# Another order for every engine of a two-layer ternary FFN kernel, with the last eight steps written out call by call

## What was changed

- The ten written-out steps at the start become twelve, and all five engines get a new order in `step`, with some calls at another lag (`round_h`, `take_h`, `round_x0`, `take_x0`, `keep_x1` and two quarters of `second` one step earlier, weight loads partly later). `BANKS` is a new table to match.
- Steps 32 to 40 no longer come from `step`. Each engine has a `finish()` with its remaining calls in an order of their own, and `LAST_USERS` gives the order of the uses of each bank there.
- ACT made three magnitudes of each matrix and DVE one (15 and 5), and ACT all 20 roundings. Now ACT makes 17 magnitudes and 13 roundings, and DVE 3 magnitudes and 7 roundings.
- x1 of tiles 30 and 31 lives in the buffers of x. `residual1` of them waits for the last `cond0` and not for `residual2` of tiles 28 and 29.

```diff
-    LOOP_FROM, LOOP_TO, LAST = 10, TILES, TILES + 8
+    LOOP_FROM, LOOP_TO = 12, TILES
...
-    def schedule(eng, step):
+    def schedule(eng, step, finish):
         for i in range(LOOP_FROM):
             step(0, i)
         with eng.Fori(LOOP_FROM // 2, LOOP_TO // 2) as u:
             step(u, 0)
             step(u, 1)
-        for i in range(LOOP_TO, LAST + 1):
-            step(0, i)
+        finish()
...
+        MAGNITUDES = {"act": ((W1, 1), (W1, 0), (W1, 3), (W1, 2), (W2, 0), (W2, 2), (W2, 1), (W2, 3), (GATE, 0), (GATE, 2), (GATE, 3), (UP, 1), (UP, 2), (UP, 3), (DOWN, 1), (DOWN, 0), (DOWN, 2), ),
+                      "dve": ((GATE, 1), (UP, 0), (DOWN, 3), ),}
+        ROUNDINGS = {"act": ((W1, 1), (W1, 3), (W2, 2), (W2, 0), (W2, 3), (GATE, 0), (GATE, 2), (GATE, 1), (GATE, 3), (UP, 0), (UP, 3), (DOWN, 3), (DOWN, 2), ),
+                     "dve": ((W1, 0), (W1, 2), (W2, 1), (UP, 1), (UP, 2), (DOWN, 0), (DOWN, 1), ),}
...
+        def is_last(u, tile):
+
+            return isinstance(u, int) and tile >= TILES - 2
+
+        def x1_of(u, tile):
+
+            return x_sb[(tile + 1) % 2] if is_last(u, tile) else x1[tile % 2]
...
+            def round_weight(k, n):
+
+                dve.wait_ge(w_scaled, k + 1)
+                nc.vector.tensor_scalar(raw_part(k, n), raw_part(k, n), wcol[:, k, 2:3], MAGIC, ALU.mult, ALU.add)\
+                    .then_inc(w_rounded["dve"], 1)
...
-                if has(u, tile - 2):
+                if is_last(u, tile):
+                    dve.wait_ge(cond0_done, TILES)
+                elif has(u, tile - 2):
                     dve.wait_ge(y_ready, done(u, tile - 2, 1))
-                nc.vector.scalar_tensor_tensor(x1[par][:, :], bank("second")[:, :], c("d2", par),
+                nc.vector.scalar_tensor_tensor(x1_of(u, tile)[:, :], bank("second")[:, :], c("d2", par),
                                                xb[par][:, :], ALU.mult, ALU.add).then_inc(x1_ready, 1)
...
+            def finish():
...
+                cond1(0, 31)
+                turn_y(0, 29, 1)
+                had128(0, 30, 2)
+                had128(0, 30, 3)
+                down(0, 29, 0)
+                turn_x1(0, 31)
+                down(0, 29, 1)
+                gate(0, 31, 0)
+                down(0, 29, 2)
+                gate(0, 31, 1)
+                gate(0, 31, 2)
+                down(0, 29, 3)
+                up2(0, 31, 0)
+                gate(0, 31, 3)
+                turn_inter(0, 31, 0)
+                up2(0, 31, 1)
+                up2(0, 31, 2)
+                up2(0, 31, 3)
+                turn_inter(0, 31, 1)
+                had128(0, 31, 0)
+                turn_inter(0, 31, 2)
+                had128(0, 31, 1)
+                had128(0, 31, 2)
+                turn_inter(0, 31, 3)
+                had128(0, 31, 3)
+                turn_y(0, 30, 0)
+                turn_y(0, 30, 1)
+                down(0, 30, 0)
+                down(0, 30, 1)
+                down(0, 30, 2)
+                down(0, 30, 3)
+                turn_y(0, 31, 0)
+                turn_y(0, 31, 1)
+                down(0, 31, 0)
...
```

More of the change, by code:

```diff
@@ L186, in user_before @@
             if isinstance(u, int):
-                now, found = (tile + users[at][2], at), None
+                now, found, step_end = (tile + users[at][2], at), None, (LOOP_TO, 0)
+                if now >= step_end:
+                    last = LAST_SQUARES if users is SQUARES else next(last for last in LAST_USERS if (what, part, tile) in last)
+                    n = last.index((what, part, tile))
+                    if n:
+                        return last[n - 1]
+                    now = step_end
                 for n, (before, part_before, lag) in enumerate(users):
@@ L216, in adaln_ffn_kernel @@
         bias_made = sem("bias_made")
-        w_abs = sem("w_abs")
-        w_abs_last = sem("w_abs_last")
+        w_abs = {engine: sem(f"w_abs_{engine}") for engine in ("act", "dve")}
         w_total = sem("w_total")
@@ L222, in adaln_ffn_kernel @@
         w_scaled = sem("w_scaled")
-        w_rounded = sem("w_rounded")
+        w_rounded = {engine: sem(f"w_rounded_{engine}") for engine in ("act", "dve")}
         w_clipped = sem("w_clipped")
@@ new lines, in step @@
+                if first(u, i - 6):
+                    load_row("b2")
+                if has(u, i - 2):
+                    load_x(u, i - 2)
+                if has(u, i - 6):
+                    load_cw1(u, i - 6)
+                if has(u, i - 2):
+                    load_cw0(u, i - 2)
+                if first(u, i - 3):
+                    load_row("b1")
+                if has(u, i - 5):
+                    load_xb(u, i - 5)
+                if first(u, i - 1):
+                    load_raw(W2, 1)
@@ L428, in step @@
[L428 to L437, removed]
+            def finish():
+                load_cw0(0, 30)
+                load_cw0(0, 31)
+                load_cw1(0, 26)
+                load_xb(0, 27)
+                load_cw1(0, 27)
+                store_y(0, 23)
+                load_x(0, 30)
+                load_x(0, 31)
+                load_cw1(0, 28)
+                load_xb(0, 28)
+                store_y(0, 24)
+                load_cw1(0, 29)
+                store_y(0, 25)
+                load_xb(0, 29)
+                load_cw1(0, 30)
+                store_y(0, 26)
+                load_xb(0, 30)
+                store_y(0, 27)
+                load_cw1(0, 31)
+                load_xb(0, 31)
+                store_y(0, 28)
+                store_y(0, 29)
+                store_y(0, 30)
+                store_y(0, 31)
@@ L795, in step @@
             def step(u, i):
+                if first(u, i):
+                    magnitude(W1, 1)
+                    magnitude(W1, 0)
                 if first(u, i - 2):
-                    magnitude(UP, 0)
-                if first(u, i):
[L799 to L805, removed]
+                    round_weight(W2, 0)
@@ new lines, in step @@
+                if has(u, i - 5):
+                    silu_h(u, i - 5)
+                if has(u, i - 7):
+                    round_x1(u, i - 7)
+                if has(u, i - 5):
+                    gelu_h(u, i - 5)
+                if first(u, i - 2):
+                    magnitude(GATE, 2)
+                if has(u, i - 7):
+                    silu_gate(u, i - 7, 0)
+                if first(u, i - 1):
+                    round_weight(W1, 3)
+                if first(u, i - 4):
+                    round_weight(UP, 0)
@@ new lines, in step @@
+                if first(u, i - 2):
+                    magnitude(GATE, 3)
+                if has(u, i - 5):
+                    square_h(u, i - 5)
+                if first(u, i - 5):
+                    magnitude(DOWN, 1)
+                if first(u, i - 2):
+                    round_weight(W2, 3)
+                if first(u, i):
+                    magnitude(W1, 3)
+                if first(u, i - 5):
+                    magnitude(DOWN, 0)
+                if has(u, i - 7):
+                    silu_gate(u, i - 7, 1)
@@ L806, in step @@
+                if first(u, i - 2):
+                    round_weight(GATE, 0)
+                if first(u, i):
+                    magnitude(W1, 2)
+                if has(u, i - 7):
+                    silu_gate(u, i - 7, 2)
                 if first(u, i - 1):
                     magnitude(W2, 2)
[L808 to L838, removed]
+                if first(u, i - 6):
+                    round_weight(DOWN, 3)
@@ L857, in step @@
                 if has(u, i - 8):
-                    round_y(u, i - 8)
+                    take_y(u, i - 8, 1)
+                if first(u, i - 3):
+                    magnitude(UP, 2)
+                if has(u, i - 7):
+                    take_inter(u, i - 7, 1)
+                if first(u, i - 6):
+                    round_weight(DOWN, 2)
+                if has(u, i - 5):
+                    square_v(u, i - 5)
+                if first(u, i - 1):
+                    magnitude(W2, 1)
@@ new lines, in step @@
+                if first(u, i - 3):
+                    round_weight(GATE, 3)
+                if has(u, i - 7):
+                    take_inter(u, i - 7, 2)
+                if first(u, i - 2):
+                    round_weight(GATE, 2)
+                if has(u, i - 7):
+                    keep_low(u, i - 7, 0)
+                if first(u, i - 5):
+                    magnitude(DOWN, 2)
+                if first(u, i - 1):
+                    magnitude(W2, 3)
+                if first(u, i - 3):
+                    magnitude(UP, 3)
@@ new lines, in step @@
+                if first(u, i - 3):
+                    place(GATE, 1, 0)
+                if first(u, i - 4):
+                    place(GATE, 2, 1)
+                if first(u, i - 6):
+                    place(DOWN, 1, 0)
+                if has(u, i - 8):
+                    residual2(u, i - 8)
+                if first(u, i - 3):
```

(162 more changed lines are left out.)

1220 lines of the change are left out of this document (840 added, 380 removed), and 21 rows, old and new, of the table LAST_USERS.

## The computation

```python
def layer0(x, subjects, cond_w, bias, w1, b1, g, b, w2, b2):
    c = einsum('bct,bcd->bdt', x, cond_w[subjects]) + bias[subjects][:, :, None]
    h = gelu(silu(bitlinear158(c, w1, b1)))         # 512 -> 2048
    return bitlinear158(layer_norm(h, g, b), w2, b2)  # 2048 -> 512
def layer1(x, conditions, cond_w, w_gate, w_up, w_down):
    c = einsum('bct,bcd->bdt', x, cond_w[conditions])
    inter = silu(bitlinear(c, w_gate)) * bitlinear(c, w_up)   # 512 -> 2048, twice
    return einsum(act_quant(fwht(inter)), weight_quant(w_down))  # 2048 -> 512
def weight_quant(w):                    # over the whole matrix
    scale = 1.0 / clip(mean(abs(w)), 1e-5)
    return clip(round(w * scale), -1, 1) / scale
def act_quant(x):                       # by row, 8 bits
    scale = 127.0 / clip(max(abs(x), axis=-1), 1e-5)      # 128 in layer 1
    return clip(round(x * scale), -128, 127) / scale
x = x + layer0(x, ...)
x = x + layer1(x, ...)
```

## Baseline

| what | value |
|---|---|
| median of 3 runs | 1074.61 us (1074.56 to 1075.24) |
| profiled execution | 1075.66 us, span 1073.9 us |
| PE (TensorE matmul) busy | 939.6 us, 87% |
| DVE (VectorE) busy | 942.6 us, 88% |
| ACT (ScalarE) busy | 934.9 us, 87% |
| POOL (GpSimd) busy | 476.7 us, 44% |

### One profiled run, no edit

One profiled execution on the slowest core, in us unless ns is written; L12 is line 12 of the kernel. 1 busy time (PEld: TensorE's weight loads), 2 busy tenths in 40 slices (PEclk: granted clock), 3 DMA queues, 4 the chain that ended last, 5 costly groups with the idle time before them and its releaser, 6 DMA issues.

```text
span 1073.9 us, 19675 instructions
## 1 busy us (share of the span) xinstructions
PE 939.6 (87%) x5886; PEld 559.2 (52%) x5886; DVE 942.6 (88%) x960; ACT 934.9 (87%) x1076; POOL 476.7 (44%) x814
## 2 busy tenths in 40 slices
PE   1553599999999999999999999999999999998973
PEld 1441355555555555555555555555555555555541
DVE  2885679999999999999999999999999999998654
ACT  6986889999999999999999999999999999998541
POOL 0023436454454555555545454545555555544110
PEclk9976799999999999999999999999999999999986
DMA  9672000111010001000000011100110100000000
GB/s 360 242 282 108 2 23 24 33 33 34 33 32 32 32 32 32 31 31 12 30 29 25 32 32 32 32 32 32 32 32 32 32 32 22 22 12 20 11 10 10
DMA packets 32490, 52.27 MB, mean 49 GB/s; under 512 B 12228, under 2 KB 12484, under 8 KB 31044
## 3 DMA queue, kind: packets, MB, share of 16 engines
q1 hardware_dynamic: 32452, 51.79, 13.9%
HBM read 43.39 MB, written 8.39 MB: 48 GB/s over the span
## 4 chain that ended last, share of the span: by engine, by line
ACT 33%; issue 24%; PE 18%; POOL 8%; DVE 7%; ACTq 1%; POOLq 0%; DVEq 0%
PE pB L1455 6%; ACT arena L706 5%; ACT scratch L717 5%; ACT arena L757 4%; PE pB L1443 4%; DVE arena L1039 4%; ACT L710 4%; ACT arena L792 4%; PE pB L1378 3%; POOL col L515 2%; ACT hq_t L735 2%; PE pB L1407 2%; PE pB L1390 2%; ACT xq_t L701 2%; ACT arena L710 1%
## 5 line engine op out<-in xcount | busy, mean ns | idle before, releaser
L1390 PE MATMUL pB<-gate_up_t,xq_t 128*128 128x512 bf16 x1024 | 233.0, 381 | 2.3 <-DVE xq_t L1067 1.9
L1390 PEld LDWEIGHTS pB<-gate_up_t,xq_t 128*128 128x128 bf16 x1024 | 100.0, 98 | 125.1 <-DVE xq_t L1067 3.3
L1378 PE MATMUL pB<-ident,arena 128*128 128x128 f16 (+1 forms) x1520 | 144.2, 238 | 23.6 <-ACT arena L792 23.6
L1378 PEld LDWEIGHTS pB<-ident,arena 128*128 128x128 f16 (+1 forms) x1520 | 122.2, 113 | 52.3 <-ACT arena L792 31.1
L1455 PE MATMUL pB<-w_t,hq_t 128*128 128x512 bf16 x512 | 132.4, 382 | 14.3 <-ACT hq_t L735 14.2
L1443 PEld LDWEIGHTS pB<-had,arena 128*128 128x128 f32 x1024 | 130.8, 194 | 24.9 <-issue 15.9
L1390 PE MATMUL pB<-w_t,xq_t 128*128 128x512 bf16 x512 | 132.0, 381 | 3.4 <-DVE down_t L1019 2.3
L1443 PE MATMUL pB<-had,arena 128*128 128x128 f32 x1024 | 131.1, 277 | 0.3 <-ACT low_half L787 0.3
L1455 PE MATMUL pB<-down_t,arena 128*128 128x512 bf16 x512 | 129.9, 388 | 0.0
L507 POOL TENSOR_SCALAR col<-col 128x1 f32<-128x1 f32 x32 | 32.6, 1020 | 206.0 <-ACT arena L710 197.3
L1039 DVE SCALAR_TENSOR_TENSOR arena<-arena,col,lnb_rows 128x2048 f32<-128x2048 f32 x31 | 103.7, 3346 | 19.6 <-POOL col L519 19.5
(11 more groups left out here) (128 smaller groups left out, 1840.9 us busy)
## 6 DMA issues: line engine op xcount, KB each, us to landing
x<-in_x_dram SPq DMA_DIRECT2D x32, 256.0 KB, 2.8
xb<-in_x_dram SPq DMA_DIRECT2D x32, 256.0 KB, 2.8
out_dram<-arena SPq DMA_DIRECT2D x32, 256.0 KB, 2.0
gate_up_t<-in_L_ffn_w_dram SPq DMA_DIRECT2D x4, 1024.0 KB, 9.0
arena<-in_L_ffn_w_dram SPq DMA_DIRECT2D x4, 1024.0 KB, 13.9
arena<-in_L_ffn_w_gate_dram SPq DMA_DIRECT2D x4, 1024.0 KB, 19.7
arena<-in_L_ffn_w_up_dram SPq DMA_DIRECT2D x4, 1024.0 KB, 5.7
arena<-in_L_ffn_w_down_dram SPq DMA_DIRECT2D x4, 1024.0 KB, 6.8
```

Of the source, the lines that this page charges most:

```text
L1378: last = nc.tensor.transpose(dst[:, b * P:(b + 1) * P], src[:, (first + b) * P:(first + b + 1) * P], eye[:, :])
L1390: last = nc.tensor.matmul(dst[:, :], x_t[:, k, :], w_t[:, k, n * D:(n + 1) * D], start=(k == 0), stop=(k == KD - 1))
```

## Measured

Run time went down by 4.1%.

| | before | after |
|---|---|---|
| median | 1074.92 us (1074.56 to 1076.51, 4 runs) | 1030.64 us (1029.56 to 1033.11, 4 runs) |
| profiled execution | 1075.66 us, span 1073.9 us | 1029.96 us, span 1028.1 us |

The ratio is 0.9589, with a 95% interval of 0.9568 to 0.9609: the kernel is 44 us faster. The forecast was 1058.5 us, between 1044 and 1070 us.

What follows compares the result with a forecast made beforehand. The prediction took TensorE, busy 291 of 300 us, to bound the middle, with no engine full at the ends. It summed 1074.6 - 1 (loop) - 10 (end) - 5 (start) = 1058.6 us and predicted 1058.5 us, between 1044 and 1070 us.

Steps and rivals of the forecast that it cites:

- all three terms: Loop in the middle 1 us less, the end 10 us less, the start 5 us less.
- The loop: 1 us forecast: In the middle, TensorE is busy 291 of 300 us; a new order wins at most 3%, put at 1 us.
- The start: 5 us forecast: At the start, seven roundings, about 13 us, go from ACT to VectorE against two magnitudes back; 5 us counted, least certain.
- The end: 10 us forecast: At the end, 4 us from x1 in another buffer and 6 us from moving tile 30's turns and down products.
- second term: At the end, tile 30's turns and down products go behind tile 31's last Hadamard products, into TensorE's 15 us wait: 6 us.
- The first term: At the end, tile 31's x1 waits for `residual2` of tile 29; another buffer removes this wait, half counted: 4 us.
- The way to the other side: In the loop, the new order leaves 1 us more waits in each of 20 tiles: about 1079 us; chance of slower 0.08.

## Review

### Why the prediction was wrong

The direction was right, and so was the place of the largest terms, the two ends. The size was not: 16 us were forecast and 44 us measured, and all three terms were too small. The main causes are at the ends. With the old shares of the weight work put back into the new kernel, it took 13.8 us more (1044.4 us); with its end made by the loop's step again, 13.7 us more (1044.3 us). Together that is 27.5 of the 44 us, where the prediction had 15 us for both ends. The other large part is the new order of the loop, 12.4 us in the traces, where the prediction had 1 us.

**The loop: 1 us forecast, 12.4 us measured.** The prediction said that TensorE, busy 291 of 300 us, bounds the loop, so that a new order can win at most 3%. That ceiling held: the loop gained 1.6%. What failed is the term: 3% of the loop's 771 us is 23 us, and 1 us was counted of it without a reason. In proportion this term missed most. VectorE (287 us) and ScalarE (283 us) were almost as busy as TensorE, and moving their calls changed the period. In the old order, one wait of TensorE was filled with another matmul: the period stayed at 28.36 us and the wait came back behind another call, 0.7 us in each tile as before. Two other changes in the old order did move it. GpSimd's bias addition, moved to where VectorE runs a maximum with one input, cut the period from 28.58 to 28.36 us, 6.0 us between tile 0 and tile 27 (and the whole time by 10.5 us, from 1075.2 to 1064.7 us). The rounding of x0, moved into the 1.2 us in which ScalarE waits for GpSimd, together with the steps of GpSimd that it needs, cut it to 28.18 us, another 4.7 us between these tiles; of the whole time only 1.1 us went, which is within the noise. The new kernel has both, a wait of 0.6 us there, and a period of 28.09 us. The last 1.8 us of the 12.4 us weren't separated. These shares are those of the old order: in the new one, the addition put back ahead of norm left the period as it was. The runs fit a circle of waits through ScalarE and GpSimd, but no run shows the whole circle. What sets the period of the new order stays open.

The waits view of ScalarE for ten tiles, before and after, shows this wait:

```profile
ACT arena L728 <- POOL col L544: 12.2, 10, 1.2
```

```profile
ACT arena L961 <- POOL col L637: 6.0, 10, 0.6
```

GpSimd's five steps behind the square of v take 2.7 us from the end of that square to the rounding of h in either order (617.13 to 619.81 us in one tile before, 620.87 to 623.55 us in one after). What changed is how much other work of ScalarE stands in between.

**The bias addition and the norm.** The prediction named no change of any instruction's duration, although norm stood in the page of the kernel before with 3.35 us and its twin, the centring of the same size, with 2.34 us. The norm starts 0.06 us behind the addition of 1.27 us and takes 1.0 us longer. With the addition moved away in the old kernel, norm takes 2.35 us. With it put back in the new one, where it is issued as the centring begins, norm takes 3.17 us in the median tile, and in 9 tiles in which the addition started first the centring took 3.38 to 3.42 us instead. The Trainium skill, "SBUF — State Buffer", section "SBUF: two separate sides", says that VectorE and GpSimd share a pair of ports as an exclusive lock. A VectorE operation with two SBUF inputs and a GpSimd operation that reads SBUF both need it, and whoever starts first holds it for the whole instruction. The traces agree: of the centring and the addition, the one that started first kept its 2.35 or 1.29 us, and the other took 3.35 or 3.42 us; and in the kernel after, where the addition runs beside operations that read PSUM, it takes 1.29 us and they take their usual 0.75 us. What such a microsecond is worth depends on the order around it: 6.0 us of loop in the old order, nothing in the new one, where ten tiles took 280.94 us either way. The first tile was finished 2.0 us sooner without it in the old order, and 2.7 us sooner in the new one, each from one pair of traces.

**The start: 5 us forecast, 17.1 us measured.** The mechanism was right, the size was not. The prediction counted 5 us of the 13 us that seven roundings take on ScalarE. With the old shares put back into the new kernel, the first tile was finished at 187.2 us instead of 173.0 us, 14.2 us later. The prediction sized this term by the sum of ScalarE's work and a wait of TensorE for a magnitude of the down matrix. In this run most of the loss came at another place, the up matrix. Up to there TensorE's same calls ran 2.5 us later. Then the roundings of the up matrix stood behind other work of ScalarE and TensorE waited 7.3 us for the first of them, so its next call came 10.0 us later, and the calls behind it ran at a granted clock of 0.51 instead of 1.00, which made it 12.8 us. In the new kernel VectorE rounds two of these parts at 95.4 us, at once when their scale is there. The 14.2 us hold for the places that the roundings were given on ScalarE; a better place there was not tried. VectorE also does a rounding in 1.29 us, where ScalarE needs about 1.9 us. The Trainium skill, "VectorE: DVE Perf Modes", section "Mode 2×_2P — use both read ports for one tensor", says that an operation with one tensor input, with input and output in SBUF, can use both read ports for it and makes two results a cycle. This trace agrees: 1.29 us for 2048 elements with one tensor input against 2.34 us for the centring with two. Of the 2.9 us of the start that are left, the shorter norm may account for 2.0 to 2.7 us. What the new order of the start is worth by itself was not measured.

**The end: 10 us forecast, 16.2 us measured.** With the end made by the loop's step again, the new kernel took 13.7 us more, so 13.7 us are the written-out order, with its place for x1. Of the other 2.5 us about 1.6 us are the stretch of lower clock in the trace before. The prediction's second term said that turns and down products of tile 30 move from ahead of tile 31's last Hadamard products into the gap behind them, for 6 us. From tile 31's second condition matmul to the last `residual2` it took 52.2 us before (1018.45 to 1070.61 us) and 45.6 us after (979.32 to 1024.90 us), 6.6 us less, and the down products of tile 30 do lie in that gap. That the number fits so well is in part luck. Before, the turns and down products took about 7.9 us there with their waits, for the 6 us that were counted; and the down products of tile 29, 3.9 us, came into the same stretch. No run moved one of them alone. The first term was too small: 4 us were forecast, and up to that condition matmul the traces gained 9.6 us, of which 7.0 us went when the end was made by the loop's step again. Its reason was wrong, and this is the step of the end that failed. The prediction said that x1 of tile 31 waited for the buffer that tile 29 still used. With only the buffer changed in the old kernel, the time did not move (ratio 1.0006, 0.9996 to 1.0015), and `residual1` of tile 31 still started right behind `residual2` of tile 29 (1018.54 and 1017.87 us). It stands behind it in VectorE's order, and the down product of tile 29 was late. In the new order it stands ahead of it, and then x1 needs another place, since tile 29's x1 in the old one is still to be read; the place gives nothing by itself. Once the order is free, the first residual of tile 31 starts at 974.7 us, 3 us after its product, where it came at 1017.6 us, 10 us after.

**The way to the other side**, a loop with 1 us more of waits in each tile, did not come: TensorE's listed waits in ten tiles fell instead, from about 7 us to about 4.4 us in all.

### What to carry to other kernels

Where three engines are over 94% busy, don't take the busiest for the one that sets the period: list the wait of each in one period, and ask which wait ends on an engine that waits itself. Filling TensorE's wait of 0.45 us gained nothing here; filling ScalarE's of 1.2 us gained 0.17 us of each period, too little to be seen in the whole time. Compare the durations of equal instructions before trusting them: here a norm of 3.35 us beside a centring of 2.34 us pointed to a GpSimd call in the wrong place, and one moved line of the old kernel gained 1%. When work is shared anew between engines at the start, look not only at the sum on the engine that gives it away, but at which engine waits for its first piece. And before a buffer is blamed for a wait, look whether the engine's own order has the same wait in it.

### What the runs showed of the hardware

GpSimd's operations on a single column can wait for VectorE as well. In the kernel before, GpSimd takes two such steps to the reciprocal deviation (L515 and L519), and in 31 of the 32 tiles one of the two spans VectorE's centring, which has two SBUF inputs. In 25 tiles it is the first, with 2.3 to 2.4 us for the 0.19 us that it takes otherwise. In 6 tiles it is the second, with 2.46 to 2.61 us for 0.55 us. The timeline of GpSimd for one of these 6, and the same operation for x0 (L480) behind it; the centring ran from 608.94 to 611.29 us:

```profile
609.24 2.46 POOL L519 TENSOR_TENSOR col<-col,powers 128x1 f32<-128x1 f32 x1
...
619.73 0.55 POOL L480 TENSOR_TENSOR col<-col,powers 128x1 f32<-128x1 f32 x1
```

So a small step of GpSimd that others wait for can cost 2 us more beside such an operation. Norm waits for the second step: VectorE stood idle 19.5 us for it before, in 30 tiles, and 1.2 us after, in 2 tiles. In the kernel after, where these steps (L608 and L612) are issued ahead of the centring, they take 0.19 and 0.55 us in 30 tiles. What this wait was worth was not measured by a run of its own.
